# Reciprocal root of the variance: Newton steps on VectorE in place of GpSimd's power, in both fronts of a macaron MoE layer

## The diff under test

GpSimd's `scales` goes away, with its places in GpSimd's queue. VectorE gets a `scales(g)` of its own, called right behind `variances(g)`. It computes half = -0.5 * ve, and a first guess of the reciprocal root from the bits of ve: the integer -0.5 * bits + 0x5f3759df, read as a float. Three Newton steps y = y * (1.5 - 0.5 * ve * y * y) follow, each of three instructions, and each instruction waits on a semaphore (`newton`) for the one ahead. These are eleven VectorE instructions on 128 x 8 elements for a group. `ve` needs one buffer in place of two, and `variances` no longer waits for an earlier `rstd`. Before step 0 `shifts(0)` moves ahead of `moments(1)`. In attention the power on GpSimd stays.

```
-        ve = [t(f"ve{r}", [P, GT]) for r in range(2)]
+        ve, sq, half = (t(m, [P, GT]) for m in ("ve", "sq", "half"))
...
-                def scales(g):
-                    pool.wait_ge(var, g + 1)
-                    wait(pool, xhr, 2 * (g - 2))
-                    pool.tensor_tensor(rs[g % 3][:], ve[g % 2][:], k.nhalf[:], ALU.pow
-                                       ).then_inc(rstd, 1)
-
-                for g in range(3):
-                    scales(g)
                 for g in range(GROUPS + 1):
...
-                    if g + 3 < GROUPS:
-                        scales(g + 3)
...
-                    wait(dve, rstd, g - 1)
-                    dve.tensor_scalar(ve[g % 2][:], mv[g % 3][:, :, 1], EPS, None, ALU.add
+                    dve.tensor_scalar(ve[:], mv[g % 3][:, :, 1], EPS, None, ALU.add
                                       ).then_inc(var, 1)
+
+                def scales(g):
+
+                    y = rs[g % 3]
+                    wait(dve, xhr, 2 * (g - 2))
+                    dve.wait_ge(var, g + 1)
+                    dve.tensor_scalar(half[:], ve[:], -0.5, None, ALU.mult)
+                    dve.tensor_scalar(y[:].bitcast(I32), ve[:].bitcast(I32), -0.5, MAGIC_ROOT,
+                                      ALU.mult, ALU.add).then_inc(newton, 1)
+                    for i in range(3):
+                        dve.wait_ge(newton, 9 * g + 3 * i + 1)
+                        dve.tensor_tensor(sq[:], y[:], y[:], ALU.mult).then_inc(newton, 1)
+                        dve.wait_ge(newton, 9 * g + 3 * i + 2)
+                        dve.tensor_tensor(sq[:], sq[:], half[:], ALU.mult).then_inc(newton, 1)
+                        dve.wait_ge(newton, 9 * g + 3 * i + 3)
+                        last = dve.scalar_tensor_tensor(y[:], sq[:], 1.5, y[:], ALU.add, ALU.mult)
+                        if i < 2:
+                            last.then_inc(newton, 1)
+                    last.then_inc(rstd, 1)
...
                     if new:
                         variances(s + 2)
+                        scales(s + 2)
...
                 moments(0)
                 variances(0)
+                scales(0)
+                shifts(0)
                 moments(1)
-                shifts(0)
                 variances(1)
+                scales(1)
```

More of the change, by code:

```diff
@@ L59 @@
 MAGIC = float(3 << 22)
+MAGIC_ROOT = float(0x5f3759df)
 @contextmanager
@@ L186, in front @@
          swhi, swlo, bhi, blo) = (sem(f"f{n}_{m}") for m in names)
-        names = ("stats", "aggr", "var", "rstd", "nmr", "passed", "xhr", "xpose", "xtr", "gate", "lgr",
+        names = ("newton", "stats", "aggr", "var", "rstd", "nmr", "passed", "xhr", "xpose", "xtr", "gate", "lgr",
                  "maxed", "found", "devr", "secr", "idxr", "onehots", "masked", "exr", "exp2",
@@ L190, in front @@
                  "slots", "rewrote", "sent1", "dests")
-        (stats, aggr, var, rstd, nmr, passed, xhr, xpose, xtr, gate, lgr, maxed, found, devr, secr,
+        (newton, stats, aggr, var, rstd, nmr, passed, xhr, xpose, xtr, gate, lgr, maxed, found, devr, secr,
          idxr, onehots, masked, exr, exp2, summed, recd, counted, placed, based, picked, atr,
```

## The computation

```
def _layernorm(x, axis=-1, eps=1e-05):
    m = jnp.mean(x, axis=axis, keepdims=True)
    v = jnp.var(x, axis=axis, keepdims=True)
    return (x - m) / jnp.sqrt(v + eps)

x = x + 0.5 * ffn(_layernorm(x))     # first front, first experts
x = x + attn(_layernorm(x))          # linear attention, 16 heads of 8
x = x + 0.5 * ffn(_layernorm(x))     # second front, second experts
```

## Baseline

| | us |
|---|---|
| median of 3 runs | 1020.25 (1019.04 to 1024.91) |
| the profiled execution | 1019.16 |
| its span, first to last instruction | 1017.4 |
| PE busy | 800.3 (79%) |
| GpSimd (POOL) busy | 590.6 (58%) |
| VectorE (DVE) busy | 588.2 (58%) |
| ScalarE (ACT) busy | 468.7 (46%) |

### Its profile

How to read it: one execution, slowest core, us unless ns; L and a number is a source line. 1 busy time by engine, 2 the same in 40 slices (tenths; PEclk the granted TensorE clock), 3 DMA queues, 4 the chain that set the end, 5 groups by cost and what they waited for, 6 DMA issues and landing times. The chain is left out here.

```text
span 1017.4 us, 20412 instructions
## 1 busy us (share of the span) xinstructions
PE 800.3 (79%) x5408; PEld 717.5 (71%) x5409; DVE 588.2 (58%) x1989; ACT 468.7 (46%) x926; POOL 590.6 (58%) x600
## 2 busy tenths in 40 slices
PE   2899999709999999238988389988841999999920
PEld 2678787609999999237777378877741999999920
DVE  5677776505555555167875477766621555555536
ACT  3466665205555555145564256556310555555510
POOL 2457777745777777533320146777774577777740
PEclk9899999959999999759999579989975999999965
DMA  9912221323333333331100001111132233333349
GB/s 275 133 47 70 66 64 51 85 71 85 101 104 102 101 104 97 117 123 58 67 1 1 1 22 35 52 48 51 51 95 68 78 101 104 99 102 104 97 155 371
DMA packets 82819, 90.42 MB, mean 89 GB/s; under 512 B 20414, under 2 KB 69451, under 8 KB 80715
## 3 DMA queue, kind: packets, MB, share of 16 engines
q1 hardware_dynamic: 63052, 45.42, 17.4%
q0 software_dynamic: 17408, 35.95, 10.7%
q10 hardware_dynamic: 2304, 8.39, 2.1%
HBM read 47.46 MB, written 44.37 MB: 90 GB/s over the span
## 5 line engine op out<-in xcount | busy, mean ns | idle before, releaser
L873 POOL DMA_INDIRECT ys<-e_y,e_x x288 | 275.8, 958 | 130.9 <-issue 88.9
L316 POOL DMA_INDIRECT xs<-f_xrow,f_slot x256 | 252.8, 987 | 82.5 <-issue 75.4
L992 PE MATMUL e_py<-w,e_at 97*128 (+1 forms) x1152 | 152.1, 274 | 0.0
L992 PEld LDWEIGHTS e_py<-w,e_at 97*128 97x128 f32 (+1 forms) x1152 | 139.9, 191 | 0.1
L897 DVE TENSOR_TENSOR e_a<-e_pu,e_sil 128x352 f32<-128x352 f32 x144 | 75.5, 524 | 97.3 <-ACT e_sil L923 92.3
L904 DVE TENSOR_SCALAR e_y<-e_py,e_x 128x128 f32<-128x128 f32 x288 | 87.8, 346 | 57.9 <-PE e_py L992 57.6
L917 ACT ACTIVATE e_xth<-e_px 128x256 fp32r<-128x256 f32 x144 | 55.2, 384 | 142.2 <-PE e_px L956 142.2
L649 ACT ACTIVATE f_sil<-f_phg,sb 128x512 f32<-128x512 f32 (+1 forms) x96 | 64.7, 685 | 100.0 <-PE f_phg L742 99.6
L756 PEld LDWEIGHTS f_pz<-sw,f_gated 128*128 128x128 f32 (+1 forms) x768 | 103.5, 197 | 9.2
L468 DVE SCALAR_TENSOR_TENSOR f_gated<-f_phg,sb,f_sil 128x512 f32<-128x512 f32 (+1 forms) x96 | 71.7, 747 | 63.4 <-ACT f_sil L649 52.9
L923 ACT ACTIVATE e_sil<-e_pu 128x352 f32<-128x352 f32 x144 | 66.7, 463 | 90.4 <-PE e_pu L969 90.4
(11 more groups left out here) (160 smaller groups left out, 1424.0 us busy)
## 6 DMA issues: line engine op xcount, KB each, us to landing
e_x<-xs SPq DMA_DIRECT2D x288, 65.0 KB
t_yt<-ys SPq DMA_DIRECT2D x8, 1024.0 KB, 4.8
c_yt<-ys SPq DMA_DIRECT2D x8, 1024.0 KB, 10.4
ys<-e_y,e_x POOLq DMA_INDIRECT x288, 2.3
xa<-in_attn_x ACTq DMA_DIRECT2D x8, 512.0 KB, 10.2
xs<-f_xrow,f_slot POOLq DMA_INDIRECT x256, 2.3
out<-xa ACTq DMA_DIRECT2D x8, 512.0 KB
f_raw<-in_ffn_w SPq DMA_DIRECT2D x32, 88.0 KB
```

Of the source, the lines that this page charges most:

```text
L316: pool.indirect_dma_start(xs, bass.IndirectOffsetOnAxis(slot[:, q, i:i + 1], 0), xrow[:, i, :], None).then_inc(done, 16)
L873: pool.indirect_dma_start(ys, bass.IndirectOffsetOnAxis(xin[r][:, t, D:D + 1].bitcast(I32), 0), y[r][:, t, :], None).then_inc(sent[r], 16)
L992: last = pe.matmul(p_y[r][:, t * D:(t + 1) * D], at[r][0:rows_, q], w2, start=c == 0, stop=c == 1, skip_group_check=True)
```

## Measured

Run time went down by 0.58%.

The changed kernel takes 1014.66 us (median of 8 runs, 1013.34 to 1015.61), the kernel before 1020.27 on the same chip (8 runs): 5.6 us less, ratio 0.9942 with a 95% interval of 0.9926 to 0.9958. The profiled execution took 1015.14, its span 1013.4, which is 4.0 less than before; the profiled execution of the kernel before stood 1.1 under that kernel's median, this one stands 0.5 over its own.

The account below looks back on a forecast made before the run. GpSimd was taken to be the last to finish in both fronts; -0.3 us in front 0 and -8.5 in front 1 sum to -8.8, taking the median 1020.25 to 1011.4, range 1006 to 1018.

Parts of the forecast that it names:

- The burst, 2.0 us per group: VectorE in both fronts: eleven added small instructions take 2.0 us per group, 16 us per front, bounds 1.6 and 4.3.
- the third rival: Both fronts: GpSimd's descriptor work holds Newton's instructions; at 3.5 us per group +6.3 us in total, 1026.6; chance 0.07.
- Front 0 pays 0.77 per step: Front 0, steps 1 to 5: the silu wait covers part of the added work, 0.77 us per step shows, 3.9 in all.
- D: Front 0: total delay from the added VectorE work, 3.9 us in steps 1 to 5 and some 1.0 in step 0, 4.9.
- Front 0 gains 0.3: End of front 0: the last send ends at 219.1 against 219.40, as VectorE takes back nearly all of GpSimd's freed 5.2.
- The first rival: Front 0, steps 1 to 5: PE catches up the late weight half; front 0 gains 4.2, time 1007.5; chance 0.12.
- send(0,1) starts 4.3 earlier: Front 1: without group 4's power ahead of it, send(0,1) starts at 622.6, not 626.86, 4.3 us earlier.
- Three powers, 5.0: Front 1: the powers of groups 5, 6 and 7 leave GpSimd's gapless run and count whole, 5.0 us.
- The sends' stretch, 0.8: Front 1: Newton's instructions lengthen GpSimd's sends by 0.2 us per burst, four bursts, 0.8 in all; bounds nothing and 4.8.
- The second rival: Front 1: port contention stretches sends by 1.2 us per burst, costing 4.8, not 0.8; time 1015.4; chance 0.12.

Follow-up runs that it names:

- the kernel with both: Newton's steps on VectorE added to the kernel before, with GpSimd's powers kept though nothing reads their result: 1030.52 us, ratio 1.0097.
- The kernels with a PSUM input: Changed kernel with front 1's low subtract taking one input from PSUM: a bank of zeros (1007.55 us) or ScalarE's copy of the turned rows (1010.55 us).
- the copy: ScalarE also copies front 1's turned rows into PSUM for the low subtract: 1017.31 us on the kernel before, 1010.55 us on the changed kernel.

## Looking back

### Why the prediction was right or wrong

The forecast was 1011.4 (1006 to 1018) and faster; 1014.66 came out, 5.6 less than before where 8.8 was forecast. The profiled execution gained 4.0: front 1 gained 6.1 instead of 8.5, and front 0 lost 1.75 instead of gaining 0.3. The mechanism was the one forecast; one term of the sum was mis-sized, with a culprit that the prediction did not have.

- *The burst, 2.0 us per group:* right where nothing disturbs it. Instructions of 0.17 us every 0.20; in step 0 of front 0 2.18 us from `ve` to the next instruction (27.22 to 29.40), forecast 2.15. But in steps 2 to 5 of front 0, and in two steps of front 1, it is 2.44 to 2.54, since one of its scalar operations fell into the second half of a send and lasted 0.29 to 0.40 us. That is the third rival's mechanism, with some 0.3 us per burst where that rival had 1.5.
- *Front 0 pays 0.77 per step:* nearly right, in part by luck. The step is 0.88 longer (PE's, 21.74 against 20.86), as much as PE's wait grew (0.28 to 1.16), and the silu wait is what covered the rest. VectorE's next instruction came 1.15 us later behind `ve` (2.53 against 1.38), not 0.77, and 0.27 of it was made up on the way to PE, where the prediction had nothing to absorb it. `rewrite(6)` moved from 193.04 to 198.56, 5.5 where D was 4.9.
- *Front 0 gains 0.3:* it ended 1.75 later. 0.6 of the miss of 2 us is D; the rest is one idle time of 1.50 (at 201.99, "issue") and one send of 1.49 us. The 1.50 is no chance: it stands at this place, 1.50 to 1.51 us, in all ten kernels without GpSimd's power in front 0, and in none of the four with it. But front 0 with the same code ended at 220.25, 221.15 and 221.94 in three profiles with Newton, and at 218.32, 219.40 and 221.76 in three with the power, so that a gain of 0.3 and a loss of 1.75 can't be told apart; the means, 221.1 and 219.8, speak for a small loss. What made the 1.50 was not tried and stays open. The first rival (front 0 doesn't pay) is out.
- *send(0,1) starts 4.3 earlier:* right, 4.4 (58.98 to 54.59), the net of 5.5 from removing and 1.1 for adding (the kernel with both starts it at 60.05).
- *Three powers, 5.0:* right, 5.1 between the kernel with both and the changed one.
- *The sends' stretch, 0.8:* wrong. It grew by 6.93 - 3.82 = 3.1. This is the step that failed. The prediction looked for it beside Newton's instructions, and there the sends kept 0.95 to 0.96. It had counted the 0.98 us wait ahead of the second subtract as room for the burst, at no price. That wait was also what kept the two subtracts from falling on one send: the earlier trace rows has 1.56 for one, the changed kernel 2.19 for two. The kernels with a PSUM input (stretch 0.64 and 0.21), and the gain of the copy, 4.1 without Newton and 6.0 with it, show the cause. Of the 3.1, 2.2 lie in the steps where the wait was closed; the rest goes with the moment at which the sends of steps 6 and 7 began. The bounds of this unknown, 0 and 4.8 us, held.

  The rule weighed in the prediction (the Trainium skill, "SBUF — State Buffer", section "Who interferes with whom": two SBUF inputs contend with a GpSimd instruction that reads SBUF) is what the kernels with a PSUM input show for the long subtract. The same section infers that such a tensor_tensor does not hold up GpSimd's descriptor work, which the prediction left out when it let all eleven instructions block a send; here one indirect send took 2.19 us beside two of them and 0.96 without the second SBUF input, so a send as a whole is held up. It is so only where the subtract runs over the send's beginning, and which part of its work waits there no run shows. That small copies and scalar operations block sends by their two-port mode no row here shows; the rows show the reverse, a send that holds up a small scalar operation.
- *The second rival* (ports, 1015.4) came nearest in time, by luck: part of its price was paid (3.1 of 4.8), not by Newton's instructions, and front 0's loss, which that rival did not have, did the rest.
- *The third rival's price* (each us over 2.0 costs 6 in front 0 and 3 in front 1) is wrong in front 0. A burst longer by 1.2 us costs 24.5 there, not 7.2, in the two profiled executions, since TensorE's clock falls; in front 1 it costs 2.4 instead of 3.6. Newton would have broken even not at 3.0 us per group but at some 2.4, an interpolation between three steps (2.0 us, 1014.66) and four (2.6 us by the measured 0.20 per instruction, 1023.55).

### What to carry to other kernels

Before you let added work fill a wait, ask what that wait keeps apart: here one wait kept two VectorE instructions from falling on one DMA issue of GpSimd, and a late VectorE made PE pause ahead of its next matmuls. Dependent small operations are best cut up and put where their engine waits anyway; the same five Newton steps took 1040.1 us in one piece and 1006.8 cut up. When an engine is in a gapless run, look beside every long instruction of it for what another engine reads at that moment, and move one input to the other memory.

### What the runs showed of the hardware

Two fp32 subtracts of 128x512 back to back with both inputs in SBUF hold one indirect send for 2.2 us instead of 0.96, though each subtract keeps its own duration; the send ends 0.83 us behind the last of them. With one input in PSUM there is no hold at all.

The other way round, a send holds up a small scalar operation of VectorE. Of the tensor_scalar instructions of 128x8 in the layer norm of all fourteen kernels, 65 began 0.53 to 0.73 us into a send: each ended within 0.03 us of the end of that send, and took up to 0.40 instead of 0.17 us. None of the 51 that began in the first 0.51 us of a send took over 0.20. Of 143 tensor_tensor and scalar_tensor_tensor instructions of that size in the same late part of a send, 141 took under 0.21.

And in front 0 TensorE's granted clock fell to 0.50 behind each of five pauses of 1.92 to 2.43 us, behind one of four of 1.75 to 1.77, and behind none of four of 1.16, so that 0.6 us more of VectorE work per step (five Newton steps in place of four) cost 16.6 us by the medians. Two pauses of 2.32 and 2.34 us at the end of front 0 brought no fall within the next 16 us.
